# A pre-norm decoder layer in float32 on 8 cores: query and key products in three rounded passes, another order of the feed-forward items

## The diff under test

- The first rounded passes now begin with the query projection. Wq is loaded and split in four quarters, by contraction rows; Wk is split in halves in a slot of its own (7, where the cross query weights go later). `project` makes three passes with 224 columns, and goes through the contraction in the outer loop. The input transposes are split straight from PSUM, without a copy in between. The orders of loads and of splits at the start are changed to fit.
- The items of the feed-forward part come in the order 5 of row 0, 4 of row 1, the last 3 of row 0, the last 4 of row 1 (before: 5, 5, 3, 3). `up_rows` is cut into two halves, with the `turn` of the item before between them and its `hadamard` behind them (before: `turn` behind the whole, and `hadamard` one item later). The late weight splits are single halves spread over the items.
- The widest butterfly level and the splits of the hidden values of row 0 are moved within the order of VectorE. `down` of row 0 begins before the last item is turned, as before, but behind the `hadamard` of the item before it.
- The last quad of `down` of row 1 is made in two column halves of 256, the second in a bank of its own, with an add and a store for each.

```diff
-ITEMS = [(j, c) for block in range(2) for j in range(NB) for c in range(*((0, TS), (TS, CHUNKS))[block])]
+ITEMS = [(j, c) for j, chunks in ((0, range(TS)), (1, range(TS - 1)), (0, range(TS, CHUNKS)), (1, range(TS - 1, CHUNKS))) for c in chunks]
 LEVELS = [(width, j, n) for block in range(2) for j in range(NB)
           for width, n in ((2, 2 * block), (2, 2 * block + 1), (4, block)) + ((8, 0),) * block]
 QUADS = (0, 2, 1, 3)
 
 
-SLOT = {"wv": 1, "ctx0": 2, "xk": 3, "ctx1": 4, "wo": 6, "xv": 5, "xo": 0, "f0": 1, "f1": 3, "f2": 6, "f3": 2, "f4": 7, "f5": 4,
+SLOT = {"wk": 7, "wv": 1, "ctx0": 2, "xk": 3, "ctx1": 4, "wo": 6, "xv": 5, "xo": 0, "f0": 1, "f1": 3, "f2": 6, "f3": 2, "f4": 7, "f5": 4,
         "f6": 5, "f7": 0, "g0": 1, "g1": 3, "g2": 6, "g3": 2}
 SPLITS = list(SLOT)
-PLAIN = ["wq", "wk", "xq"]
...
-FREE = {"xo": (("q_ready", 2), ("k_ready", 2)), "f0": (("v_ready", 2),), "f1": (("ck_ready", 8),), "f2": (("y1_ready", 2),),
+FREE = {"xq": (("k_ready", 2),), "xo": (("q_ready", 2),), "f0": (("v_ready", 2),), "f1": (("ck_ready", 8),), "f2": (("y1_ready", 2),),
         "f3": (("cv_ready", 3),), "f4": (("cq_ready", 2),), "f5": (("cv_ready", 6),), "f6": (("cv_ready", 6),),
         "f7": (("y2_ready", 2),), "g0": (("rows_ready", TS + 1),), "g1": (("rows_ready", TS + 2),),
         "g2": (("rows_ready", TS + 3),), "g3": (("rows_ready", TS + 4),)}
...
+LATE_SPLITS = {2: (("f5", 0),), 3: (("f5", 1),), 4: (("f6", 0),), 5: (("f6", 1),), 6: (("f7", 0),), 7: (("f7", 1), ("g0", 0)),
+               8: (("g0", 1),), 9: (("g1", 0), ("g1", 1)), 10: (("g2", 0),), 11: (("g2", 1),), 12: (("g3", 0),), 14: (("g3", 1),)}
+
 ROW_PARTS = ("wo", "xo")
 
 
-WARM = (18, 1, 3)
+WARM = (15, 1, 3)
...
             for j in range(NB):
                 sp.dma_start(x[:, j], dram["x"][:, j]).then_inc(x_in[j], 16)
-            sp.wait_ge(x_in[0], 16)
-            load("wq")
-            sp.wait_ge(x_in[1], 16)
-            load("wk")
-            for half in range(2):
-                sp.wait_ge(arrived["wq", half], 16)
-            load("wv")
-            for half in range(2):
-                sp.wait_ge(arrived["wk", half], 16)
-            load("ctx0")
-            for half in range(2):
-                sp.wait_ge(arrived["wv", half], 16)
-            load("xk")
+            for c in range(KC):
+                if c:
+                    sp.wait_ge(x_in[0] if c == 1 else x_in[1] if c == 2 else wq_in[0], 16)
+                sp.dma_start(raw[0][:, c * D:(c + 1) * D], dram["wq"][:, c * D:(c + 1) * D]).then_inc(wq_in[c], 16)
+            turns = [(name, half) for name in ("wk", "wv", "ctx0", "xk") for half in range(2)]
+            for n, (name, half) in enumerate(turns):
+                sp.wait_ge(wq_in[n + 1] if n < 3 else arrived[turns[n - 3]], 16)
+                load(name, (half,))
...
-            for j in range(NB):
-                sp.wait_ge(s["out_ready"], j + 1)
-                sp.dma_start(dram["out"][j], x[:, j]).then_inc(s["out_done"], 16)
-            sp.wait_ge(s["out_done"], 16 * NB)
+            for n, (j, d) in enumerate(((0, slice(0, D)), (1, slice(0, HC)), (1, slice(HC, D)))):
+                sp.wait_ge(s["out_ready"], n + 1)
+                sp.dma_start(dram["out"][j][:, d], x[:, j, d]).then_inc(s["out_done"], 16)
+            sp.wait_ge(s["out_done"], 16 * 3)
...
-            def project_plain(name, mts, out, ready):
-
-                w = plain[name][:].rearrange("p (c d) -> p c d", c=KC)
-                for o, mt in enumerate(mts):
-                    for c in range(KC):
-                        if mts[0] == 0 and o == 0 and c % 2 == 0:
-                            pe.wait_ge(arrived[name, c // 2], 16)
-                        last = pe.matmul(out[:, o * PT:(o + 1) * PT], w[:, c, mt * P:(mt + 1) * P], x32[:, c], start=c == 0, stop=c == KC - 1)
-                last.then_inc(s[ready], 1)
+            def project(name, mts, out, ready):
+
+                w = [part[:].rearrange("p (c d) -> p c d", c=KC) for part in slots[0 if name == "wq" else SLOT[name]]]
+                for c in range(KC):
+                    if name == "wq":
+                        pe.wait_ge(s["wq_lo"], c + 1)
+                    elif mts[0] == 0 and c % 2 == 0:
+                        split_ready(name, c // 2)
+                    for low in range(2):
+                        if name == "wq" and c == 0:
+                            pe.wait_ge(s["xt_lo_done" if low else "xt_hi_done"], NB)
+                        for o, mt in enumerate(mts):
+                            at, m = out[o // 2][:, o % 2 * PT:(o % 2 + 1) * PT], slice(mt * P, (mt + 1) * P)
+                            first, done = c == 0 and low == 0 and o % 2 == 0, c == KC - 1 and low == 1
+                            last = pe.matmul(at, w[0][:, c, m], xt[low][:, c], start=first, stop=done, skip_group_check=True)
+                            if not low:
+                                pe.matmul(at, w[1][:, c, m], xt[0][:, c], start=False, stop=False, skip_group_check=True)
+                            if done and o % 2:
+                                last.then_inc(s[ready], 1)
...
-            def up_rows(p):
+            def up_rows(p, kcs):
 
                 j, c = ITEMS[p]
                 if p >= 4:
                     pe.wait_ge(s["rhf_done"], p - 3)
                 split_ready(f"f{c}")
-                for kc in range(KC):
+                for kc in kcs:
                     last = three_pass(pe, bank[p % 4][0:T, :].rearrange("t (two d) -> t two d", two=2),
                                       both(xt, slice(None), kc, slice(j * T, (j + 1) * T)), both(chunk(c), slice(None), kc), kc == 0, kc == KC - 1)
-                last.then_inc(s["rows_ready"], 1)
+                if kcs[-1] == KC - 1:
+                    last.then_inc(s["rows_ready"], 1)
...
-            def down(j, quad, parts=range(4)):
+            def down(j, quad, out, parts=range(4), d=slice(0, D), alone=False):
 
                 pe.wait_ge(s["hid_lo_done"], KC * j + QUADS.index(quad) + 1)
                 for f in (4 * quad + part for part in parts):
@@ -473,8 +482,9 @@
                     name = f"g{t // 2}"
                     split_ready(name, group)
                     at = group * 2 * D + t % 2 * D
-                    last = three_pass(pe, bank[6 + j][0:T, :], both(hid, slice(None), f, slice(j * T, (j + 1) * T)),
-                                      [part[:, at:at + D] for part in slots[SLOT[name]]], f == 0, f == FT - 1)
+                    last = three_pass(pe, out[0:T, d], both(hid, slice(None), f, slice(j * T, (j + 1) * T)),
+                                      [part[:, at + d.start:at + d.stop] for part in slots[SLOT[name]]], f == 0 or alone and f % 4 == 0, f == FT - 1,
+                                      skip_group_check=True)
...
-            pe.wait_ge(s["x32_done"], 2)
-            project_plain("wq", (0, 1), bank[2], "q_ready")
-            project_plain("wq", (2, 3), bank[3], "q_ready")
+            project("wq", (0, 1, 2, 3), (bank[2], bank[3]), "q_ready")
             pe.wait_ge(s["diag_in"], 16 * 2 * HQ)
             pe.matmul(bank[5][:, 0:P], down_bd, down_bd, start=True, stop=True)
             pe.matmul(bank[5][:, P:2 * P], down_bd, up_bd, start=True, stop=True).then_inc(s["folds_ready"], 1)
-            project_plain("wk", (0, 1), bank[0], "k_ready")
+            project("wk", (0, 1), (bank[0],), "k_ready")
             pe.wait_ge(s["folds_done"], 2)
             for half in range(2):
                 pe.wait_ge(s["qraw_done"], half + 1)
                 pe.matmul(bank[6 + half][:, 0:2 * PT], fold_q[:], qraw[:, 2 * half:2 * half + 2].rearrange("p c n -> p (c n)"),
                           start=True, stop=True).then_inc(s["qf_ready"], 1)
-            project_plain("wk", (2, 3), bank[1], "k_ready")
+            project("wk", (2, 3), (bank[1],), "k_ready")
             split_ready("wv")
-            pe.wait_ge(s["xt_lo_done"], 2)
             rows("wv", 0, bank[4][0:T, :]).then_inc(s["v_ready"], 1)
...
-                up_rows(p)
+                up_rows(p, range(2))
+                if p >= 2:
+                    turn(p - 1)
+                if p == 2:
+                    hadamard(0)
+                up_rows(p, range(2, KC))
                 if p == 1:
                     cross_output(1)
-                if p >= 1:
-                    turn(p - 1)
+                    turn(0)
                 if p >= 2:
-                    hadamard(p - 2)
+                    hadamard(p - 1)
             last = len(ITEMS) - 1
-            hadamard(last - 1)
-            down(0, QUADS[0], (0, 1))
+            down(0, QUADS[0], bank[6], (0, 1))
             turn(last)
-            down(0, QUADS[0], (2, 3))
+            down(0, QUADS[0], bank[6], (2, 3))
             hadamard(last)
             for quad in QUADS[1:]:
-                down(0, quad)
-            for quad in QUADS:
-                down(1, quad)
+                down(0, quad, bank[6])
+            for quad in QUADS[:-1]:
```

(178 more changed lines are left out.)

2 lines of the change are left out of this document (removed).

## The computation

```python
# x (16,112,512); ctx (16,375,512); 16 heads of 32
x = x + self_attention(layernorm(x))      # q = h @ Wq.T, k = h @ Wk.T, v = h @ Wv.T, each head also times Wdown (32x32)
x = x + cross_attention(layernorm(x), ctx, mask)   # its output is scaled and normalised before it is added
x = x + ffn(layernorm(x))

def ffn(x):                                # W1, W3 (2048,512), W2 (512,2048)
    hidden = silu(x @ W1.T) * (x @ W3.T)
    hidden = fwht(hidden)                  # Walsh-Hadamard transform over the 2048 hidden values
    return hidden @ W2.T
```

## The kernel as it stood

| | us |
|---|---|
| median of 3 runs | 212.89 (212.35 to 214.96) |
| the profiled execution, its own time | 214.35 |
| the profiled execution, span of the slowest core | 212.6 |
| busy in that span: TensorE / VectorE / ScalarE / GpSimd | 194.4 / 135.8 / 94.0 / 26.1 |
| share of the chain that ended last: TensorE / VectorE / DMA | 80% / 7% / 5% |
| cores | 205.2 to 212.6 |

### Profiler output for the unedited kernel

One profiled execution on the slowest core, in us unless ns is written; L12 is line 12 of the kernel. 1 busy time (PEld: TensorE's weight loads), 2 busy tenths in 40 slices (PEclk: granted clock), 3 DMA queues, 4 the chain that ended last, 5 costly groups with the idle time before them and its releaser, 6 DMA issues.

```text
span 212.6 us, 3794 instructions; the slowest of 8 cores (205.2 to 212.6 us)
## 1 busy us (share of the span) xinstructions
PE 194.4 (91%) x1540; PEld 157.2 (74%) x1540; DVE 135.8 (64%) x253; ACT 94.0 (44%) x177; POOL 26.1 (12%) x40
## 2 busy tenths in 40 slices
PE   8599999999999999999977997899999992599992
PEld 8499879989777878897766775677777771477771
DVE  2704479778767549768893886956678458828201
ACT  0306467856737437454572535261746224413000
POOL 2200004602460006000110025000000000000000
PEclk9969999999999999999996999699999999579999
DMA  3999699999560009305860023007880000000101
GB/s 109 240 266 259 193 235 227 283 201 195 143 220 0 3 6 252 140 3 201 193 204 3 0 56 141 5 0 197 262 331 5 0 0 0 0 3 0 43 0 43
DMA packets 9828, 24.77 MB, mean 117 GB/s; under 512 B 1991, under 2 KB 3271, under 8 KB 9812
## 3 DMA queue, kind: packets, MB, share of 16 engines
q1 hardware_dynamic: 9284, 24.45, 41.2%
q10 hardware_dynamic: 528, 0.10, 0.2%
HBM read 24.08 MB, written 0.46 MB: 115 GB/s over the span
## 4 chain that ended last, share of the span: by engine, by line
PE 80%; DVE 7%; DMA 5%; issue 3%; ACT 2%; POOL 1%; POOLq 0%; DVEq 0%; ACTq 0%
PE bank L81 18%; PE bank L83 17%; PE bank L82 17%; PE bank L331 7%; PE bank L427 4%; PE bank L341 3%; DMA raw<-in_wq 3%; PE bank L466 3%; PE bank L412 2%; PE bank L383 2%; DMA x<-in_x 2%; DVE stage L889 1%; PE bank L460 1%; PE bank L376 1%; PE bank L391 1%
## 5 line engine op out<-in xcount | busy, mean ns | idle before, releaser
L825 DVE TENSOR_TENSOR slot_lo<-raw,slot_hi 128x1024 fp32r<-128x1024 f32 (+1 forms) x38 | 45.2, 1214 | 7.4 <-ACT slot_hi L609 7.2
L609 ACT ACTIVATE slot_hi<-raw 128x1024 fp32r<-128x1024 f32 (+1 forms) x38 | 38.1, 1028 | 3.0 <-DMA raw<-in_f 1.3
L81 PE MATMUL bank<-slot_hi,xt_hi 128*112 128x512 f32 x88 | 38.0, 432 | 0.0
L83 PE MATMUL bank<-slot_hi,xt_lo 128*112 128x512 f32 x88 | 34.9, 396 | 0.0
L82 PE MATMUL bank<-slot_lo,xt_hi 128*112 128x512 f32 x88 | 34.9, 396 | 0.0
L81 PE MATMUL bank<-slot_hi 128*128 128x376 f32 (+1 forms) x56 | 21.2, 378 | 0.0
L82 PE MATMUL bank<-slot_lo,slot_hi 128*128 128x376 f32 (+1 forms) x56 | 20.2, 361 | 0.0
L83 PE MATMUL bank<-slot_hi,slot_lo 128*128 128x376 f32 (+1 forms) x56 | 20.2, 360 | 0.0
L83 PEld LDWEIGHTS bank<-slot_hi,xt_lo 128*112 128x112 f32 x88 | 15.6, 177 | 5.1
L81 PEld LDWEIGHTS bank<-slot_hi,xt_hi 128*112 128x112 f32 x88 | 15.7, 179 | 4.7 <-issue 0.5
L82 PEld LDWEIGHTS bank<-slot_lo,xt_hi 128*112 128x112 f32 x88 | 15.7, 178 | 4.1
(11 more groups left out here) (114 smaller groups left out, 321.0 us busy)
## 6 DMA issues: line engine op xcount, KB each, us to landing
raw<-in_f SPq DMA_DIRECT2D x16, 512.0 KB, 6.2
raw<-in_g SPq DMA_DIRECT2D x8, 512.0 KB, 6.2
raw<-in_ctx SPq DMA_DIRECT2D x4, 375.0 KB, 8.2
raw<-in_wq SPq DMA_DIRECT2D x2, 512.0 KB, 6.8
wk_plain<-in_wk SPq DMA_DIRECT2D x2, 512.0 KB, 8.7
raw<-in_wv SPq DMA_DIRECT2D x2, 512.0 KB, 6.3
raw<-in_xk SPq DMA_DIRECT2D x2, 512.0 KB, 6.0
raw<-in_wo SPq DMA_DIRECT2D x8, 128.0 KB, 6.5
```

Of the source, the lines that this page charges most:

```text
L81: pe.matmul(out, w[0], m[0], start=start, stop=False, **kind)
L83: return pe.matmul(out, w[1], m[0], start=False, stop=stop, **kind)
L609: act.activation(hi, src, ACT.Copy).then_inc(s["split_hi"], 1)
L825: dve.tensor_tensor(lo, src, f32(hi), ALU.subtract).then_inc(s["split_lo"], 1)
```

## Timing with the edit

Change in run time: -4.6%.

The changed kernel took 202.71 us (median of 4 runs, 201.90 to 203.76). Against runs of the kernel before on the same chip its time is 0.9537 of theirs, 95% interval 0.9498 to 0.9577. That is about 9.9 us of 212.9 us (the difference of the two medians is 10.2 us). In some executions the cores of a die showed a lower granted clock and the time was some per cent longer; such executions are left out of the times and ratios here. The profiled execution took 203.76 us, with a span of 202.2 us on its slowest core.

The account below looks back on a forecast made before the run. TensorE, busy for 91% of the span, was taken to set the end. Terms 4 + 5.9 + 2.5 + 1 - 2 + 0.5 gave 11.9 us, some lost in attention: 202.0 us, between 197.0 and 207.5.

Parts of the forecast that it names:

- The projections: Query and key products at the start: 96 rounded passes need 10.6 us instead of 14.4 us and begin sooner; 4 us gained.
- The long wait of the feed-forward part: Feed-forward part: the 5.9 us wait for the turned copy goes, since row 0 is complete three items earlier.
- The half clock behind that wait: Some 12 passes behind the 5.9 us wait took 0.43 us instead of 0.23 us; another 2.5 us gained.
- The early wait: Near the first feed-forward items: of the 2.2 us wait there, about 1 us goes.
- what later turns would cost: Feed-forward items: a turn follows its rows by half an item and VectorE is late for some; 2 us come back.
- Loss in attention: Attention: some of the 11.9 us is lost, as softmax on other engines must keep up with an earlier start.
- The tail: End of the kernel: an add of 256 columns instead of 512 and half a store give 0.5 us.
- The rival: Projections: a 224-column rounded pass takes 0.38 us, 96 take 36.5 us, time ends near 227 us; chance of slower 0.08.

## Review

### Why the prediction was right in its sum and wrong in its first term

The forecast was 202.0 us, and 202.71 us was measured, 9.9 us under the kernel before. The direction and the size came out, but by errors that cancel: that the sum is so near is luck. Term by term, from stages in the traces (medians of 8 cores). They are parted by the first `attend`, which is the first product of probabilities and values in self attention, by the bias product of the first `cross_output`, and by the first product with W2:

- **The projections, forecast 4 us faster: this step failed.** The passes themselves cost what was estimated: 0.11 us each at 224 columns, 5.4 us for the 48 of the query. The Trainium skill (TensorE: Matmul & The Clock Gate, "Back-to-back issue gap") gives N/2.4 + 2.5 ns for the gap of isolated matmuls at the full clock, which makes 96 ns at 224 columns, an estimate; the trace has 0.11 us, a little more. But 14.4 us, the time they were set against, was that of a core whose query ran partly at a half clock (granted 0.76 from 9 to 16 us, 7.99 us for the query's records where as many of the key took 2 x 3.19 us); at full clock, as on five of the eight cores, it is 12.8 us (4 x 3.19 us), and the passes (2 x 5.4 = 10.8 us) save 2 us, not 3.8 us. Yet from the first query product to the first `attend` it takes 30.9 us, where it took 29.1 us; three kernels with the new start took 30.9 to 32.6 us there, three with the old one 28.2 to 29.1 us. With the rest of the change left out, the new projections alone took 216.26 us, 1.3% more than the kernel before; with only the projections put back to plain float32, the kernel took 200.63 us, and not 202.71 us. What the forecast left out is what the passes need first. Wq and Wk must be split too, on the same ScalarE and VectorE that split the value, context and context key weights; the loads had been put in a stricter chain, so that a core moved 206 GB/s from 9 to 16 us instead of 278 GB/s (medians of the cores); and the context key splits moved behind a copy that waits for TensorE. The forecast priced TensorE in a stretch whose end is set by the arrival and the splits of weights and by the softmax behind them. With the loads issued earlier a core moved 282 GB/s again and the stretch took 30.1 us, but 0.8 us is less than executions of one start differ by (1.7 us); splitting the context key weights ahead of that copy cut the wait ahead of the first `attend` from 1.2 to 0.4 us on one core and left it on another. How the loss divides between the extra splits, the order of splits and copies and that of the loads stays open; that three fewer warm-up products on TensorE have a part in it was not tested either.
- **The long wait of the feed-forward part, forecast 5.9 us: right, and more came with it.** In every core of the kernel before, TensorE stood 5.9 or 6.0 us ahead of a Hadamard product just before the first product with W2, for a turned copy that stood behind other splits on ScalarE. It now waits 0.4 or 0.5 us. The reason given (row 0 complete three items earlier) was wrong in its count and half of the cause: the last chunk of row 0 comes one item earlier (item 11, not 12). The new order alone left 2.6 us of the wait and took 208.12 us; the whole change with the items in their old order left 1.1 us and took 205.0 us, with the costly projections in it. Either way most of the wait goes, and together they leave 0.4 or 0.5 us.
- **The half clock behind that wait, forecast 2.5 us: right.** The products with W2 took 25.3 us before and 23.1 us after, 2.2 us less, and 23.1 us also with the new order of the items alone, on the cores where the clock stayed up.
- **The early wait, forecast 1 us, and what later turns would cost, forecast 2 us lost: both too dark.** The wait of 2.2 to 2.9 us at the `turn` of the third item is gone on every core. It ended with a butterfly of the first item on VectorE, which ran two weight splits and the normalising of row 1 ahead of it and now runs them behind. With the items in their old order the wait is gone as well; with the new order alone it stayed. It also had a half clock behind it on six of the eight cores, which the forecast missed. And VectorE is hardly ever late: with its splits in halves spread over the items, the only waits left are 0.7 us at the `turn` of the eleventh item and 0.4 us at the `hadamard` ahead of the W2 products, 1.1 us in all. From the bias of the first `cross_output` to the first W2 product it is 8.4 us less, where the three terms gave 4.9 us.
- **Loss in attention, forecast about 1 us: none.** The stage from the first `attend` to the bias takes 60.5 us in both kernels. What is late at its start is as late at its end, which is also why nothing that the projections lost was made up later.
- **The tail, forecast 0.5 us: 0.9 us** (3.85 to 2.97 us from the last product to the end).

The main cause of the 9.9 us is the feed-forward part, where TensorE no longer waits 5.9 us ahead of the W2 products and 2.2 to 2.9 us at the third item: 8.4 us up to the first W2 product and 2.2 us of clock behind it. The start costs 1.5 us in these two executions (it begins 0.3 us sooner and lasts 1.8 us longer), and the tail gives 0.9 us. Over four executions each, the median core took 196.8 us with plain projections in the changed kernel and 198.8 us with the new ones.

The early wait and its clock in the kernel before and after, core 6 from 126 to 140 us (columns: sum, TensorE, weight load, VectorE, ScalarE and GpSimd busy, granted clock, DMA share, GB/s), before and then after:

```profile
126.00:140.00 14.00, 12.27 (x54) 9.50 (x55) 11.13 (x24) 4.77 (x11) 0.31 (x1) 0.88 0.16 45
```
```profile
126.00:140.00 14.00, 14.00 (x71) 11.09 (x70) 11.85 (x29) 8.49 (x18) 0.22 (x1) 1.00 0.23 77
```

Before, TensorE is idle for 1.7 us of this stretch, and a granted clock of 0.88 over 14 us costs up to as much again, by an estimate (0.12 x 14 = 1.7 us), as passes with 512 columns took 0.43 us at 1.2 GHz behind the long wait and 0.23 us at 2.4 GHz elsewhere. Afterwards it is never idle and never slowed, and runs 71 instead of 54 instructions.

The rival, that a narrow rounded pass would take as long as a whole plain product (0.38 us), is refuted by the same trace. The Trainium skill says in "FP8 and Floating Point Precision" ("TensorE Precision Notes") that true float32 makes four passes through the array. The trace comes near it: 0.38 us for a plain product with 224 columns is 3.4 times the 0.11 us of a rounded pass, not 4 times, so that three of those cost only a little less than one of the plain kind.

### What to carry to other kernels

Three rounded passes save little against a plain float32 product on TensorE (3 x 0.11 against 0.38 us here), and they ask for two more passes over the weights on other engines; at the start of a kernel, where loads and splits set the pace, that was a loss. Price such a change by the stage and by when its operands are ready, not by the busy time of one engine. And where one long wait sits behind a queue of splits and copies in program order, earlier turns and butterflies with the late work in small pieces took away more of it (1.1 of 5.9 us left) than a better order of the items did (2.6 us left), and the half clock went with it.

### What the runs showed of the hardware

- A rounded pass shows no step in its price down to 224 columns: 0.11 us at 224, 0.17 us at 376, 0.23 us at 512 columns, start to start, at full clock.
- In the kernel before, a wait of TensorE of 2.2 to 2.9 us at the `turn` of the third item (2.7 us on core 6, up to 127.7 us) was followed by a stretch at half the granted clock on six of eight cores, and on the other two (2.4 us) it was not. After the change no core has that wait, and the granted clock from 126 to 140 us is 1.00 on all eight; the waits of 0.7 and 0.4 us that are left further on were followed by no fall. With the new order alone, a wait of 2.6 us left the W2 products at full speed on five of eight cores (23.1 us, 24.1 to 24.5 us on the other three), so such a wait doesn't always bring the clock down.
- Between the first `attend` and the bias of the first `cross_output`, seven of eight kernels agree to 0.01 us in the median of the cores (60.55 us), and the eighth, where six cores had a granted clock of 0.81 for a while, took 60.9 us. So a difference of a microsecond can be placed in such a stage, even where whole runs scatter by more. It can't in the stretch from the query to the first `attend`, where loads land: three kernels with the old start took 28.2, 28.7 and 29.1 us in the median of the cores, and three with the new one 30.9, 31.1 and 32.6 us.
